# Softplus in a selective-scan kernel: the three parts summed by TensorE with the identity in place of two VectorE additions

### Which function is being tuned?

```python
xz = jnp.einsum('bld,ed->ble', seq, in_proj_w)
u, z = jnp.split(xz, 2, axis=-1)
u = silu(causal_conv(u, conv_w) + conv_b)
dt, Bm, Cm = jnp.split(jnp.einsum('bld,ed->ble', u, x_proj_w), [DT_RANK, DT_RANK + D_STATE], axis=-1)
dt = jax.nn.softplus(jnp.einsum('blr,dr->bld', dt, dt_proj_w) + dt_proj_b)
A = -jnp.exp(A_log)
def step(h, inputs):
    dt_t, B_t, C_t, u_t = inputs
    dA = jnp.exp(dt_t[:, :, None] * A)
    h = dA * h + (dt_t * u_t)[:, :, None] * B_t[:, None, :]
    return h, jnp.einsum('bdn,bn->bd', h, C_t)
```

### What does the change do?

The rounding term is made with its sign turned: ScalarE writes `-(1 + e)` to a new SBUF tile NW (before: `1 + e` to WPD), and VectorE adds 1 and `e` to it in place. TensorE then multiplies RL, LG and NW by the identity into one accumulation group in WPD, and VectorE's two additions and their semaphore go. On TensorE the sum of chunk k+1 stands in slot 0 of chunk k behind that slot's B projection and ahead of the quad sum; that of chunk 0 stands behind the first B projection and ahead of the conv of chunk 1.

```diff
+        NW = sb("NW", [P, T])
+        MONE = sb("MONE", [P, 1])
...
+            def dt_sum(k):                                   # TensorE
+                pe.wait_ge(s_adt, k + 1)
+                if k == 0:
+                    pe.wait_ge(s_wr, 16)
+                nc.tensor.matmul(WD_[:, 0, :], ID, RL[:], start=True, stop=False)
+                pe.wait_ge(s_lm, k + 1)
+                nc.tensor.matmul(WD_[:, 0, :], ID, LG[:], start=False, stop=False)
+                pe.wait_ge(s_cc, k + 1)
+                nc.tensor.matmul(WD_[:, 0, :], ID, NW[:], start=False, stop=True).then_inc(s_ss, 1)
...
             b_step(0)
+            dt_sum(0)
             u_step(1)
             token(1)
...
                     if s == 3 and k + 2 < NCH:
                         c_step(k + 2)
+                    if s == 0 and k + 1 < NCH:
+                        dt_sum(k + 1)
                     if m:
                         sum_quad(m - 1)
...
             def log_dt(k):                                   # ScalarE
-                passed(act, s_dt, k)
+                passed(act, s_ss, k)
                 nc.scalar.activation(LG[:], EY[:], ACT.Ln, bias=ONE[:]).then_inc(s_lg, 1)
-                nc.scalar.activation(WD_[:, 0, :], EY[:], ACT.Identity, bias=ONE[:]).then_inc(s_w1, 1)
+                nc.scalar.activation(NW[:], EY[:], ACT.Identity, scale=-1.0, bias=MONE[:]).then_inc(s_w1, 1)
...
             def log_parts(k):                                # VectorE
-                nc.vector.scalar_tensor_tensor(LG[:], WD_[:, 0, :], 1.0, LG[:], ALU.is_gt, ALU.mult).then_inc(s_lm, 1)
+                passed(dve, s_ss, k)
+                nc.vector.scalar_tensor_tensor(LG[:], NW[:], -1.0, LG[:], ALU.is_lt, ALU.mult).then_inc(s_lm, 1)
                 dve.wait_ge(s_lm, k + 1)
-                nc.vector.scalar_tensor_tensor(WD_[:, 0, :], WD_[:, 0, :], 1.0, EY[:], ALU.subtract,
-                                               ALU.subtract).then_inc(s_cc, 1)
-
-            def dt_sum(k):
-                dve.wait_ge(s_cc, k + 1)
-                nc.vector.tensor_tensor(WD_[:, 0, :], RL[:], WD_[:, 0, :], ALU.subtract).then_inc(s_ss, 1)
+                nc.vector.scalar_tensor_tensor(NW[:], NW[:], 1.0, EY[:], ALU.add, ALU.add).then_inc(s_cc, 1)
+
+            def du_product(k):
                 dve.wait_ge(s_ss, k + 1)
-                nc.vector.tensor_tensor(WD_[:, 0, :], LG[:], WD_[:, 0, :], ALU.add).then_inc(s_dt, 1)
-
-            def du_product(k):
-                dve.wait_ge(s_dt, k + 1)
                 passed(dve, s_odu, 16 * k)
                 nc.vector.tensor_tensor(DU[:], U[k % 2][:], WD_[:, 0, :], ALU.mult).then_inc(s_du, 1)
...
-                            dt_sum(k + 1)
                             du_product(k + 1)
```

More of the change, by code:

```diff
@@ L208, in build @@
         s_cc = sem("correction_ready")
-        s_ss = sem("relu_added")
-        s_dt = sem("dt_ready")
+        s_ss = sem("dt_summed")
         s_dts = sem("dt_copied")
@@ L758, in _ @@
             nc.vector.memset(ONE[:], 1.0)
+            nc.vector.memset(MONE[:], -1.0)
             nc.vector.memset(EPS_C[:], LN_C_EPS)
@@ L938, in _ @@
             log_parts(0)
-            dt_sum(0)
             du_product(0)
```

### What did one profiled run look like?

The page is one execution under the profiler, slowest core; times in us unless marked ns, Lnnn a source line. Parts: engine busy times, 40 slices in busy tenths (PEclk is TensorE's granted clock), DMA queues, the critical chain, the costliest instruction groups (busy, mean ns, idle before and its releaser), DMA issues.

```text
span 677.2 us, 6186 instructions
## 1 busy us (share of the span) xinstructions
PE 481.6 (71%) x1572; PEld 184.2 (27%) x1572; DVE 575.6 (85%) x629; ACT 405.5 (60%) x676; POOL 491.1 (73%) x148
## 2 busy tenths in 40 slices
PE   4646686686978576684866767575775646799996
PEld 3312232331413132230312313131231212244442
DVE  4459999999999999999999999999999979465553
ACT  3645776858586776848668595766858635301100
POOL 0028898989789898988989898898989967500000
PEclk9857788878677786867869677686867857699999
DMA  5299183653729184563936649183662940021210
GB/s 189 68 247 214 39 184 93 129 140 83 174 52 217 60 169 120 109 164 87 202 85 143 144 86 205 56 192 94 134 162 68 209 141 8 0 86 47 93 63 32
DMA packets 35899, 81.03 MB, mean 120 GB/s; under 512 B 4944, under 2 KB 6880, under 8 KB 33432
## 3 DMA queue, kind: packets, MB, share of 16 engines
q1 hardware_dynamic: 35720, 80.28, 48.9%
q10 hardware_dynamic: 144, 0.36, 0.1%
HBM read 68.22 MB, written 12.40 MB: 119 GB/s over the span
## 4 chain that ended last, share of the span: by engine, by line
DVE 35%; PE 25%; issue 21%; ACT 14%; DMA 2%; POOL 2%; SPq 1%; DVEq 0%; ACTq 0%; POOLq 0%
DVE HS L887 20%; DVE DB L869 7%; PE DA L531 4%; ACT DA L654 3%; ACT L734 3%; ACT L730 3%; PE WPU L393 3%; PE BQ L428 3%; PE WPU L531 2%; PE YP L442 2%; PE BQ L540 2%; PE DA L540 2%; PE WPD L531 2%; DVE WPD L855 2%; DVE LG L846 2%
## 5 line engine op out<-in xcount | busy, mean ns | idle before, releaser
L1033 POOL TENSOR_TENSOR PR<-HS,CREP 128x2048 f32<-128x2048 f32 x72 | 326.0, 4528 | 54.5 <-DVE HS L887 54.5
L887 DVE TENSOR_TENSOR_SCAN HS<-DA,CARRY,DB 128x512 f32<-128x512 f32 (+1 forms) x256 | 301.8, 1204 | 16.8 <-ACT DA L654 16.4
L654 ACT ACTIVATE DA<-DTREP,AN 128x512 f32<-128x512 f32 x288 | 196.2, 685 | 128.6 <-DVE HS L887 124.0
L1043 POOL TENSOR_TENSOR DB<-DUREP,BS 128x1024 f32<-128x1024 f32 x72 | 170.4, 2367 | 41.5 <-DMA DUREP<-scr_du 36.7
L428 PE MATMUL BQ<-U,WB 128*128 128x512 f32 x144 | 112.0, 871 | 68.3 <-DVE DB L869 65.2
L448 PE MATMUL YP<-PR,PB 128*32 128x512 f32 x576 | 104.1, 757 | 33.7 <-POOL PR L1033 33.6
L869 DVE TENSOR_TENSOR DB<-DUREP,BQ 128x1024 f32<-128x1024 f32 x72 | 86.1, 1196 | 7.1 <-DMA DUREP<-scr_du 6.7
L887 DVE TENSOR_TENSOR_SCAN HS<-DA,HINIT,DB 128x512 f32<-128x512 f32 (+1 forms) x64 | 62.8, 997 | 6.9 <-ACT DA L654 6.8
L435 PE MATMUL WPZ<-YZ,PB 128*128 128x256 f32 x72 | 34.0, 619 | 40.6 <-DVE YZ L895 40.6
L428 PEld LDWEIGHTS BQ<-U,WB 128*128 128x128 f32 x144 | 30.3, 241 | 113.6 <-DVE DB L869 99.9
L753 ACT ACTIVATE DTREP<-DUREP 128x1024 f32<-128x1024 f32 x8 | 8.4, 1056 | 73.2 <-DVE DUREP L978 73.2
(11 more groups left out here) (134 smaller groups left out, 527.6 us busy)
## 6 DMA issues: line engine op xcount, KB each, us to landing
DUREP<-scr_du SPq DMA_DIRECT2D x72, 256.0 KB, 4.3
DTREP<-scr_dt SPq DMA_DIRECT2D x72, 256.0 KB, 7.3
CREP<-scr_c SPq DMA_DIRECT2D x72, 256.0 KB, 10.3
scr_du<-DU SPq DMA_DIRECT2D x18, 256.0 KB, 2.0
scr_dt<-DTS SPq DMA_DIRECT2D x18, 256.0 KB, 2.1
GU<-in_gate_up SPq DMA_DIRECT2D x8, 512.0 KB, 4.1
X<-in_x SPq DMA_DIRECT2D x4, 576.0 KB, 6.4
DN<-in_down SPq DMA_DIRECT2D x8, 256.0 KB, 2.8
```

Source lines behind the costliest of these rows:

```text
L654: nc.scalar.activation(DA[:, n % RING_A, :], DTREP[k % 2][:, r, :], ACT.Exp, scale=AN[:, 4 * q + r:4 * q + r + 1]).then_inc(s_da, 1)
L887: ins = nc.vector.tensor_tensor_scan(H[m % 2][:, r, cols], DA[:, n % RING_A, cols], DB[m % 2][:, r, cols], start[:, at:at + 1], ALU.mult, ...
L1033: nc.gpsimd.tensor_tensor(PR[m % 2][:], H[m % 2][:], CREP[k % 2][:, q, :].unsqueeze(1).to_broadcast([P, NR, T]), ALU.mult).then_inc(s_prod, 1)
L1043: nc.gpsimd.tensor_tensor(DB[m % 2][:, 2:4, :], DUREP[k % 2][:, 2:4, :], BS[m % 2][:].unsqueeze(1).to_broadcast([P, 2, T]), ALU.mult).then ...
```

### What were the times without the change?

| what | before |
|---|---|
| median of 3 runs | 680.03 us (679.75 to 680.54) |
| profiled execution | 679.03 us |
| its span | 677.2 us |
| mean granted TensorE clock | 0.788 of full speed |
| busy: VectorE, GpSimd, TensorE, ScalarE | 85%, 73%, 71%, 60% |
| the two additions, L853 and L855, 18 times each | 0.67 and 0.70 us median |
| VectorE's longest wait by total, scan for the decay | 23.2 us in 20 waits |

### What was predicted before the run?

VectorE was taken as the bound mid-kernel, so delay between its scans counts 17 times. 680 us plus 22 for DU's later start (additions gone, TensorE's chain in their place) plus 3 in the head gave 705 us, between 690 and 724.

### What happened to the run time?

Run time went up by 6.8%.

The changed kernel takes 726.8 us (median of 4 runs, 723.39 to 730.34) against 679.97 us before: a ratio of 1.068, with a 95% interval of 1.064 to 1.073. The profiled execution took 725.01 us and its span is 723.2 us, 46.0 us more than before. Its mean granted TensorE clock is 0.867, against 0.788.

A forecast was written before the change was run, and what follows sets the result against it.

The forecast's parts named there:

- masked log and rounding term are ready in time: Mid-kernel, before TensorE's identity products: both VectorE results were taken to hold nothing up, so the products run back to back.
- the sign: Direction of the whole kernel's change: slower by over 0.2% was given 0.90, faster by over 0.2% 0.07.
- The two additions: VectorE between the scan of group 2 and DU, chunks 1 to 17: additions and gaps, 1.35 us, go.
- TensorE's chain: B projection, then three identity products before DU: DU starts 1.3 us later in each of 17 chunks, 22 us.
- The prediction's other side: TensorE holds the high clock from the projection on: DU 1.0 us earlier per chunk, 666 us; faster had chance 0.07.
- the main side: Likeliest case: clock rises after the first identity product; products end at 320.2, with semaphore DU near 320.4, 1.3 us later.
- The head: Before the first scan: chunk 0's sum precedes chunk 1's conv and the token products on TensorE, 3 us more.

### Why was the prediction wrong?

**The main cause.** Slower was forecast and slower it became, but 705 us was said and 726.8 measured, outside the range of 690 to 724. The failed step is "masked log and rounding term are ready in time", the two VectorE operations that mask the log of the softplus and make its rounding term. The sum gave them no term of their own, so they stood at what they took before, 0.67 and 0.70 us. The change moved their first input, 1 + e, from PSUM to the SBUF tile in which the rounding term is then made for TensorE, and so both inputs lay in SBUF. Beside a running GpSimd operation they then took 2.1 and 2.7 us (medians), each ending some 0.55 us after that operation; in the two chunks where GpSimd was idle, but for the first 0.07 us in one of them, they took 0.67 to 0.69. Over 18 chunks the two lines are busy 79.1 us instead of 24.6: 54.5 us more on the engine that sets the time. With the input alone put back in PSUM, the changed kernel took 675.89 us, 50.9 less, so the input need not have moved for TensorE to get its operand. With the input alone moved to SBUF in the kernel before, that kernel took 733.85 us, 53.7 more, with TensorE's work untouched. These two runs show the cause from both sides. They also show that the sign came out right by luck: with the input in PSUM, and so without this effect, the changed kernel was 4.2 us faster than the kernel before.

The Trainium skill has it: its page "Advanced Engine Details and Errata", section "GPSIMD Details", says that the Pool engine shares a read and a write interface with VectorE and conflicts with VectorE instructions that have two SBUF inputs. The Trainium skill's page "SBUF — State Buffer", section "SBUF: two separate sides", says that the pair is an exclusive lock: of such a VectorE instruction and a GpSimd instruction that reads SBUF, the one that starts first has it for the whole instruction, and the other blocks. The trace agrees: with GpSimd running on inputs in SBUF, the masked log went from 0.67 to 2.1 us and ended just after GpSimd's instruction did.

**The two additions, right.** 1.35 us in each of 17 chunks, 23 us, was said to lie on the path. With TensorE's products left out (dt is then the bare projection) and the input in PSUM, DU, the product of dt and U behind the additions, started 1.44 us sooner in each chunk and the kernel took 658.39 us.

**TensorE's chain, wrong in size and in sign.** DU, which now waits for TensorE's three products, was said to start 1.3 us later per chunk, 22 us in all, because the projection and the first identity product would run at the lower clock. Freed of the SBUF conflict, DU started 0.41 us earlier on average (60.1 us from masked log to DU over 17 chunks instead of 67.1). The chain ran with the granted clock at 1.00 in nine chunks, where DU came 1.2 us earlier, and at 0.58 to 0.67 in eight, where it came 0.4 to 0.8 us later. In seven of those eight it was not the projection but the products behind it that ran at the lower level. The rows of before showed the clock of a TensorE with less to do: 0.50 to 0.75 in the same stretches. The prediction's other side, that the added work keeps the upper level, at 1.0 us earlier per chunk (a figure that leaves out the 0.2 us for the semaphore counted on the main side), was thus true in half of the chunks. This error and the first one pulled opposite ways: 705 missed by 22 us, and not by more, through their partial cancelling.

**The head, near.** 3 us more before the first scan were estimated, since the conv of chunk 1 and the token products now stand behind chunk 0's sum. The first scan started 4.0 us later, of which 1.3 were lost ahead of that sum, and 2.8 later in the changed kernel with the input in PSUM.

**Where it went, after.** In chunks 1 to 17, 54.5 us of longer VectorE operations, less 23.3 of additions, plus 9.8 of DU's waits for TensorE make 41.0; the stretch between masked log and DU measured 41.7. With 4.0 in the head that is 45.7 of the 46.0 us by which the span grew.

### What carries over to other kernels?

Where a change moves an operand of a VectorE operation from PSUM to SBUF, look at what GpSimd runs in those microseconds before taking the old duration over: two SBUF inputs beside a GpSimd operation cost 1.4 to 2.0 us each here, and with one of them in PSUM the two operations took 0.66 and 0.69 us beside the same GpSimd work. Such a wait is counted as busy time, so compare durations per line, median against minimum, and not only the list of waits. And don't price new TensorE work by the clock of rows that had less of it: give both levels, and weigh them.

### What did the runs show of the hardware?

VectorE's wait for GpSimd stands in no list of waits; it lengthens the instruction. VectorE's busy time rose from 575.6 to 607.8 us while it did fewer operations (594 instead of 629). GpSimd pays less: its drive beside the masked log took 2.80 us instead of 2.36, in each of 16 chunks, and it started while that one short operation was still running. VectorE's other operations in the chunks have an input in PSUM, and they did not grow: the scan, whose decays lie in PSUM, took a median of 1.28 us in both kernels.

The times spread more with the new TensorE work. With the input back in PSUM, ten runs lay between 672.07 and 678.72 us, where the kernel before, with the clock mostly at the lower level in the same stretches, stayed within 678.09 to 682.80 in all of its runs. The time goes with the run's mean granted clock: 0.898 and 0.896 in the two fastest of the ten (672.07 and 673.33), 0.874 in the two slowest (677.94 and 678.72). The clock levels by chunk told above are those of the fastest.
